# Group norm and head sums of a recurrent layer moved to channels on partitions, in a fused four-layer kernel on 8 cores

## Chip, cores, metric

One Trainium2 chip, 8 cores, no communication between them. The batch of 16 is split, two sequences per core. The metric is the device time of the slowest core in microseconds. A profile is one execution, read on its slowest core.

## The reference

Input x is 16 x 128 x 256 (sequence, tokens, channels), a context tensor has the same shape. Four layers follow one another: L0 cross attention with 32 query heads and layer norm, L1 cross attention over channels that gives a mean and a standard deviation, L2 cross attention with 16 heads and a gate, and L3, a recurrent layer, which is where the change lies:

```python
# L3, H = 32 heads of S = 8 channels
xn  = _ln(x, ln1_w, ln1_b);  sx = _token_shift(xn, state[:, i1])
...
w = exp(-exp(time_decay + tanh(x5[:, :, 1] @ decay_w1) @ decay_w2))
r, k, v = (x5[:, :, 3] @ Wr.T), (x5[:, :, 0] @ Wk.T), (x5[:, :, 2] @ Wv.T)
g = silu(x5[:, :, 4] @ Wg.T)
def step(s, rkvw):                       # one token
    a = k_t[:, :, :, None] * v_t[:, :, None, :]
    out = einsum('bhk,bhkd->bhd', r_t, u * a + s)
    return (a + w_t[:, :, :, None] * s, out)
att = outs                               # B x T x (H S)
m   = mean(a4, axis=-1);  var = mean((a4 - m) ** 2, axis=-1)      # over the 8 of a head
att = ((a4 - m) * rsqrt(var + EPS)) * gn_w + gn_b
x   = x + att * g @ Wo.T
# then a second norm, a second token shift and a gated feed-forward
```

## The kernel before

A core treats its two sequences as **lanes** 0 and 1. Each engine (`pe`, `act`, `dve`, `pool`) has a generator `sequence(c)` that issues lane c's work in pieces, one piece between two `yield`s; `turns` interleaves the two generators by the string of that engine in `ORDER` (a 0 or 1 advances that lane by one piece, a w in TensorE's string issues a keep-warm matmul on ones into a free PSUM bank). An engine's order is thus fixed: an instruction that waits holds all behind it, of either lane. Lanes have four PSUM banks each. All waits are semaphores, counted by name with `at(name, k)`.

L3 has channels on partitions (two halves of 128, `n`) and tokens along the row, so that the recurrence over tokens is a scan along the row. `A3[c][:, d]` holds the state for value component d (8 of them). In pairs i = 0 to 3 of two components, VectorE multiplies the values by the keys (L1460) and scans (L1464); POOL multiplies pairs 0 to 2 by r (L1168), VectorE pair 3 (L1479). What goes around that:

- **Repeated values.** v comes out of TensorE with tokens on partitions (`to_tokens`, L357). ScalarE writes it four times, each time two components repeated eight times (`repeat_values`, L850, 128x512), and TensorE transposes four blocks of each (`values_of_two`, L759) so that each of a head's eight channels has the value of component d.
- **Head sums.** `sums_of_two` (L789) adds the eight channels of a head with GSEL, 128x32, each component in another 32-column part of the array; u r k goes the same way (L791). ScalarE copies the sums (`SUMS`, L850), TensorE transposes them (L798).
- **Group norm**, tokens on partitions, ten VectorE instructions each waiting for the one before: bonus (L1488), sum (L1490), mean (L1492), difference (L1493), square (L1494), variance (L1495), times gate (L1497), then after ScalarE's square root (L1074) reciprocal (L1500), product (L1501), bias (L1502). POOL has multiplied the gate by gn_w and gn_b (L1174, L1176).
- TensorE transposes y (L370), ScalarE copies it (L850), TensorE projects it (`o3`, L357), VectorE adds the residual (`X4`, L1505), takes the norm, and after TensorE's and ScalarE's part the second token shift (`SX`, L1425). The feed-forward (fk3, fr3, fv3) and the store follow.

The mixing before it (`MAA`, L730) gives the five mixed inputs `X5` (`x53` on POOL, L1163); L744 is the decay's second matmul, L1469 the product r u k, L1473 the gate.

## Time and profile before

| | |
|---|---|
| median of 3 runs | 170.2 us (170.04 to 170.33) |
| the profiled execution, its own time | 170.19 us |
| span of its slowest core (2) | 168.4 us |
| spans of the eight cores | 167.0 to 168.4 us |
| mean granted TensorE clock | 0.977 to 0.98 |
| busy: TensorE, VectorE, ScalarE, POOL | 142.7, 122.5, 92.0, 40.8 us |

The span runs from the first to the last instruction of the core; the execution's own time holds 1.79 us more. Busy shares are averages over four layers with different limits, so that the stage around the change has to be looked at by itself. In the profile's rows PE is TensorE, PEld its weight loads, DVE VectorE, ACT ScalarE and POOL GpSimd. A row such as `134.87 1.56 DVE PROB L1464` gives start, length, engine, the tile written and the line.

### The profile page before, as it was taken

What the parts mean: (1) busy time and instruction counts of PE and PEld (TensorE: products, weight loads), DVE (VectorE), ACT (ScalarE), POOL (GpSimd) and SP (SyncE); (2) the same over time, 40 slices, a digit from 0 to 9 for tenths busy, and PEclk for the clock granted to TensorE, in tenths of its full rate; (3) what the DMA queues carried; (4) which work ended last, traced back from release to release, by engine and by line L of the source; (5) the groups of instructions that cost most, each with busy time, mean ns of one, the idle gap of its engine ahead of it and who ended that gap; (6) DMA issues with size and microseconds to landing.
All of it is one profiled execution on the core that took longest, in us unless ns stands there. A gap on an engine that the chain in (4) does not pass through costs nothing.

```text
span 168.4 us, 3158 instructions; the slowest of 8 cores (167.0 to 168.4 us)
## 1 busy us (share of the span) xinstructions
PE 142.7 (85%) x1228; PEld 86.5 (51%) x1240; DVE 122.5 (73%) x255; ACT 92.0 (55%) x191; POOL 40.8 (24%) x75
## 2 busy tenths in 40 slices
PE   6989988989989899999967888889999843986972
PEld 2665654656545444433444555478886621432751
DVE  5069999647899999710159875667799999978762
ACT  2259799976832656898777266316616451026210
POOL 8500010001000000484000000116359470340640
PEclk9999999999999999999999999999999996599999
DMA  5999991000000000000000000000000000000001
GB/s 159 157 288 278 345 301 30 0 2 0 4 0 0 4 0 0 0 4 0 4 0 0 0 4 0 0 6 2 2 0 0 4 0 0 0 0 0 0 4 62
DMA packets 3749, 6.99 MB, mean 42 GB/s; under 512 B 1203, under 2 KB 2451, under 8 KB 3478
## 3 DMA queue, kind: packets, MB, share of 16 engines
q1 hardware_dynamic: 3444, 6.75, 14.1%
q8 instruction: 10, 0.16, 0.4%
q10 hardware_dynamic: 290, 0.04, 0.2%
q14 instruction: 5, 0.04, 0.1%
...
## 4 chain that ended last, share of the span: by engine, by line
PE 45%; DVE 35%; ACT 8%; issue 6%; POOL 3%; POOLq 0%; DVEq 0%; ACTq 0%
PE PB L357 11%; PE PB L841 7%; DVE NM L1339 5%; DVE NM L1253 5%; PE PB L573 4%; PE PB L381 4%; PE PB L580 4%; DVE PROB L1464 3%; PE PB L730 3%; PE PB L386 2%; ACT PROB L980 2%; DVE PROB L1460 2%; POOL KT L1182 2%; ACT L857 2%; PE PB L676 1%
## 5 line engine op out<-in xcount | busy, mean ns | idle before, releaser
L841 PE MATMUL PB<-OPEN 128*128 128x512 bf16 (+1 forms) x101 | 28.3, 365 | 2.3 <-DVE ONES L1194 1.5
L980 ACT ACTIVATE PROB<-PB 128x512 f32<-128x512 f32 x32 | 17.8, 598 | 5.3 <-PE PB L573 5.2
L1127 POOL TENSOR_TENSOR RSTD<-VE,NHALF 128x1 f32<-128x1 f32 x6 | 3.5, 583 | 66.8 <-DVE VE L1222 66.8
L1339 DVE TENSOR_REDUCE NM<-PB 128x4 f32<-128x1024 f32 x16 | 18.7, 1217 | 0.3 <-PE PB L556 0.2
L841 PEld LDWEIGHTS PB<-OPEN 128*128 128x128 bf16 x112 | 10.0, 101 | 12.1 <-issue 6.5
L850 ACT ACTIVATE PB<-M 128x512 f32<-128x512 f32 (+1 forms) x18 | 14.0, 789 | 2.4 <-PE PB L393 2.2
L850 ACT ACTIVATE QN<-PB 128x512 f16<-128x512 f32 (+2 forms) x14 | 7.4, 536 | 14.5 <-PE PB L789 5.8
L1168 POOL TENSOR_TENSOR PROB<-PROB,OTT 128x512 f32<-128x512 f32 x6 | 8.9, 1490 | 12.3 <-DVE PROB L1464 12.3
L1464 DVE TENSOR_TENSOR_SCAN PROB<-WS,PROB 128x512 f32<-128x512 f32 x8 | 11.1, 1382 | 0.3
L850 ACT ACTIVATE OTT<-PB 128x512 f32<-128x512 f32 (+1 forms) x16 | 8.4, 523 | 4.1 <-PE PB L357 2.2
L928 ACT ACTIVATE PROB<-PB 128x512 f32<-128x512 f32 x16 | 9.3, 595 | 2.0 <-PE PB L463 1.7
L573 PE MATMUL PB<-QT,KT 27*128 27x256 f16 x64 | 9.8, 273 | 0.2
L1253 DVE TENSOR_REDUCE NM<-PB 128x8 f32<-128x1024 f32 x8 | 9.5, 1218 | 0.0
L580 PE MATMUL PB<-PROB,V 128*32 128x256 f32 x128 | 8.6, 385 | 0.8 <-ACT PROB L980 0.8
L381 PE MATMUL PB<-IDH,QN 128*128 128x128 f16 x96 | 7.1, 219 | 2.4 <-DVE QN L1228 1.5
L1361 DVE RECIPROCAL RS<-PB 128x32 f32<-128x32 f32 x2 | 0.7, 358 | 11.6 <-PE PB L386 11.6
L357 PE MATMUL PB<-PROB,W 128*128 128x128 f32 (+2 forms) x56 | 8.2, 283 | 0.1
L386 PE MATMUL PB<-ID,OTT 128*128 128x128 f32 x40 | 6.2, 282 | 2.4 <-ACT OTT L850 2.4
L857 ACT ACT_TABLE_LOAD x5 | 6.4, 1283 | 3.2 <-issue 3.1
L850 ACT ACTIVATE KN<-PB 128x512 f16<-128x512 f32 (+1 forms) x10 | 6.0, 599 | 3.8 <-PE PB L357 3.4
L1163 POOL TENSOR_TENSOR PROB<-PROB,XNT 128x256 f32<-128x256 f32 x8 | 6.9, 884 | 4.2 <-DVE PROB L1442 4.1
L381 PEld LDWEIGHTS PB<-IDH,QN 128*128 128x128 f16 x96 | 5.7, 97 | 4.1 <-DVE QN L1347 1.5
...
## 6 DMA issues: line engine op xcount, KB each, us to landing
...
W<-in_wall SPq DMA_DIRECT2D x1, 1024.0 KB, 11.0
...
```

Of the source, the lines that this page charges most:

```text
L357: last = mm(dst, lhs[n], weights[n], start=(n == 0 and not biased), stop=(n == len(lhs) - 1 and bias is None))
L381: last = pe.transpose(dst[:, P * n:P * n + P], src[:, P * n:P * n + P], IDH[:, :])
L386: last = pe.transpose(bank(k + n // 4)[:, P * (n % 4):P * (n % 4) + P], OTT[:, c, piece, :], ID[:, :])
L573: last = mm(bank(u % 2)[:, D * k:D * k + D], KT1[rows_, c, 4 * k + tt_, :], QT[rows_, c, tt_:8:4, :], start=True, stop=True)
L580: last = mm(PB[32 * jj:32 * jj + 32, 4 * c + 2 + tt_ // 2, D * (tt_ % 2):D * (tt_ % 2) + D], V1[:, c, H1 * half + 4 * tt_ + jj, :], PROB[: ...
L841: mm(free, OPEN[:, 0:P], OPEN[:, 0:free.shape[-1]], start=True, stop=True)
L850: return act.activation(o, a, ACT.Copy, scale=scale)
L857: act.activation(IDLE_ACT[:, n:n + 1], ONES[:, 0:1], function)
L980: act.activation(PROB[:, c, u % 8, :], bank(u % 2), ACT.Exp).then_inc(sem["exp_done1"], 1)
L1253: dve.tensor_reduce(NM[:, c, :].rearrange("p (k g) -> p g k", g=4)[:, g0:g0 + 2, 4 * half:4 * half + 4], pair(2 - 2 * (n % 2)).rearrange(" ...
L1339: dve.tensor_reduce(NM[:, c, 16 * a + 8 * p:16 * a + 8 * p + 8].rearrange("p (t u) -> p u t", u=4)[:, j0:j0 + 2, :], pair(2 * (n % 2)).rea ...
L1464: dve.tensor_tensor_scan(run, flat(WS[:, c]), run, 0.0, ALU.mult, ALU.add).then_inc(sem["sc3"], 1)
```

## The change

Values, sums, gate and norm stay with channels on partitions to the end.

- v and g are projected by `to_channels`. The values are repeated by TensorE: one matmul of a constant 128x128 matrix per component (`SEL`, now 18 such matrices), 256 columns, instead of transposes of ScalarE's copies.
- The sums use constants that repeat the sum over all eight channels and subtract the head's mean at once: all eight components add up in one PSUM region. The bonus (v times the sum of r u k) is a product on VectorE (`BON`) between two matmuls.
- The variance is ScalarE's square and two matmuls of 16 columns, the square root as before, then the reciprocal is copied over eight columns (`RB`) and transposed. gn_w and gn_b are columns (`HG`), applied by ScalarE (`GW`, `GB`). The bias part goes through Wo by itself, added in PSUM.
- The constants are loaded in the last DMA on SP's queue (128x2304 instead of 128x48), and the row constants shrink.
- The four strings of `ORDER` are new, for all layers.

```diff
-BC = {"gamma0": 0, "beta0": 1, "gnw": 2, "gnb": 3}
+BC = {"gamma0": 0, "beta0": 1}
...
-    "dve": "000001001100010001100110010111101100110000100001001011010101111111111100010101000101111010010110001000011010011010011111001101011101000111",
+    "dve": "0000010011000100011001100101111011001100001000010001110101011111111111000101010010101111001001101000110001100001011110101010101101011011011100",
...
-                to_tokens(bank(0)[:, 0:D], "v3", X5[c][:, MIX["v"]]).then_inc(sem["v3_p"], 1)
+                to_channels(bank(0)[:, 0:D], "v3", X5[c][:, MIX["v"]]).then_inc(sem["v3_p"], 1)
...
                 def values_of_two(i):
-                    name, k = VREP3[i]
-                    pe.wait_ge(sem[name], at(name, k))
+                    if i == 0:
+                        pe.wait_ge(sem["vch3"], at("vch3", 1))
                     if i >= 2:
                         pe.wait_ge(sem["a3"], i - 1)
-                    for n in range(2 * NC):
-                        last = pe.transpose(bank(1 + i % 2)[:, P * n:P * n + T], VREP[c][i][:, P * n:P * n + P], ID[:, :])
+                    for d in range(2):
+                        last = mm(bank(1 + i % 2)[:, D * d:D * d + D], SEL[:, 2 * i + d, :], KV3[c][:, 1, :], start=True, stop=True)
...
+                pe.wait_ge(sem["ruk3"], at("ruk3", 1))
+                pe.wait_ge(sem["gt3"], at("gt3", 1))
+                mm(bank(3)[:, 0:D], SEL[:, 2 * S3 + 1, :], flat(RUK[:, c]), start=True, stop=True).then_inc(sem["ruks3"], 1)
+                yield
                 def sums_of_two(i):
                     pe.wait_ge(sem["pr3"], at("pr3", i + 1)) if i < 3 else pe.wait_ge(sem["pr3_last"], at("pr3_last", 1))
-                    if i == 2:
-                        pe.wait_ge(sem["ruk3"], at("ruk3", 1))
                     for d in (2 * i, 2 * i + 1):
-                        j, half = d % 4, d // 4
-                        dst = PB[32 * j:32 * j + 32, 4 * c + 3 * half, 0:D]
-                        last = mm(dst, GSEL[:, 16:48], flat(A3[c][:, d]), start=True, stop=(d != 4))
-                        if d == 4:
-                            last = mm(dst, GSEL[:, 0:32], flat(RUK[:, c]), start=False, stop=True)
-                    if i % 2:
-                        last.then_inc(sem[("sums3", "sums3b")[i // 2]], 1)
-                def sums_to_tokens(half):
-                    pe.wait_ge(sem["sums3_sb"], at("sums3_sb", half + 1))
-                    for n in range(NC):
-                        last = pe.transpose(bank(1)[:, D * n + P * half:D * n + P * half + P],
-                                            SUMS[c][:, D * half + P * n:D * half + P * n + P], ID[:, :])
-                    last.then_inc(sem[("att3_t", "att3_tb")[half]], 1)
-                pe.wait_ge(sem["values3"], at("values3", 1))
+                        last = mm(bank(0)[:, 0:D], SEL[:, S3 + d, :], flat(A3[c][:, d]), start=(d == 0), stop=(d == S3 - 1))
+                    return last
                 sums_of_two(0)
                 yield
                 sums_of_two(1)
                 yield
-                pe.wait_ge(sem["gt3"], at("gt3", 1))
+                pe.wait_ge(sem["bon3"], at("bon3", 1))
+                mm(bank(0)[:, 0:D], SEL[:, 2 * S3, :], BON[c], start=False, stop=False)
+                yield
                 sums_of_two(2)
                 yield
-                pe.wait_ge(sem["a3"], 3)
-                sums_to_tokens(0)
-                yield bank(0)
-                sums_of_two(3)
-                yield bank(0)
-                sums_to_tokens(1)
+                sums_of_two(3).then_inc(sem["sums3"], 1)
+                yield bank(1)
+                pe.wait_ge(sem["gw3"], at("gw3", 1))
+                for n in range(NC):
+                    mm(bank(2)[:, 0:D], GB[c][:, P * n:P * n + P], wcol("o3", n), start=(n == 0), stop=False)
+                yield bank(1)
+                pe.wait_ge(sem["sq3"], at("sq3", 1))
+                for n in range(NC):
+                    last = mm(bank(3)[:, 16 * n:16 * n + 16], SQ[c][:, P * n:P * n + P], SEL[:, 2 * S3 + 1, 0:P:S3], start=True, stop=True)
+                last.then_inc(sem["gvar3"], 1)
+                yield bank(1)
+                pe.wait_ge(sem["grs3"], at("grs3", 1))
+                for n in range(NC):
+                    last = pe.transpose(bank(1)[:, P * n:P * n + P], RB[c][:, P * n:P * n + P], ID[:, :])
+                last.then_inc(sem["rb3"], 1)
                 yield bank(0)
                 pe.wait_ge(sem["y3"], at("y3", 1))
-                turn_two(0, Y[c]).then_inc(sem["y3_t"], 1)
-                yield bank(1)
-                pe.wait_ge(sem["yt3_sb"], at("yt3_sb", 1))
-                to_tokens(bank(0)[:, D:2 * D], "o3", YT[c]).then_inc(sem["y3_o"], 1)
-                yield bank(2)
+                for n in range(NC):
+                    last = mm(bank(2)[:, 0:D], YT[c][:, n, :], wcol("o3", n), start=False, stop=(n == NC - 1))
...
-                def repeat_values(i):
-                    return copy(VREP[c][i].rearrange("p (d h k) -> p d h k", d=2, k=S3),
-                                values[:, 2 * i:2 * i + 2, :, None].broadcast_to([P, 2, H3, S3]))
                 act.wait_ge(sem["v3_p"], at("v3_p", 1))
-                repeat_values(0).then_inc(sem["vrep3"], 1)
+                copy(KV3[c][:, 1, :], bank(0)[:, 0:D]).then_inc(sem["vch3"], 1)
...
+                act.wait_ge(sem["gt3"], at("gt3", 1))
+                for k, tile in enumerate((GW[c], GB[c])):
+                    for n in range(NC):
+                        last = act.activation(tile[:, P * n:P * n + P], GT[c][:, P * n:P * n + P], ACT.Copy, scale=HG[:, c, n, k:k + 1])
+                last.then_inc(sem["gw3"], 1)
+                yield
                 load_table(ACT.Sqrt)
+                act.wait_ge(sem["sums3"], at("sums3", 1))
+                act.activation(SQ[c], bank(0)[:, 0:D], ACT.Square).then_inc(sem["sq3"], 1)
...
-                tt(GB[c], GT[c], BCR[:, BC["gnb"], :], ALU.mult).then_inc(sem["pool"], 1)
-                pool.wait_ge(sem["pool"], own("pool"))
-                tt(GT[c], GT[c], BCR[:, BC["gnw"], :], ALU.mult).then_inc(sem["gw3"], 1)
...
+                    if i == 2:
+                        dve.wait_ge(sem["ruks3"], at("ruks3", 1))
+                        tt(BON[c], KV3[c][:, 1, :], bank(3)[:, 0:D], ALU.mult).then_inc(sem["bon3"], 1)
...
-                then(tt(att, KV3[c][:, 1, :].rearrange("p (n h d) -> p n h d", h=16, d=S3),
-                        sums[:, :, 16:32, 4:5].broadcast_to([P, NC, 16, S3]), ALU.mult))
-                then(tt(att, att, sums[:, :, 0:16, :], ALU.add))
-                then(dve.tensor_reduce(G8[:, c, 0, :], h3(ATT[c]), X_AXIS, ALU.add))
-                then(stt(h3(DD[c]), b8(G8[:, c, 0, :]), -1.0 / S3, h3(ATT[c]), ALU.mult, ALU.add))
-                then(tt(SQ[c], DD[c], DD[c], ALU.mult))
-                dve.tensor_reduce(G8[:, c, 1, :], h3(SQ[c]), X_AXIS, ALU.add).then_inc(sem["gvar3"], 1)
+                dve.wait_ge(sem["sq3"], at("sq3", 1))
                 dve.wait_ge(sem["gw3"], at("gw3", 1))
-                then(tt(ATT[c], DD[c], GT[c], ALU.mult))
+                then(tt(ATT[c], bank(0)[:, 0:D], GW[c], ALU.mult))
                 yield
                 dve.wait_ge(sem["gstd3"], at("gstd3", 1))
-                then(dve.reciprocal(G8[:, c, 2, :], G8[:, c, 2, :]))
-                then(tt(h3(Y[c]), h3(ATT[c]), b8(G8[:, c, 2, :]), ALU.mult))
-                tt(Y[c], Y[c], GB[c], ALU.add).then_inc(sem["y3"], 1)
+                then(dve.reciprocal(G8[:, c, 2, :], G8[:, c, 1, :]))
+                dve.tensor_copy(RB[c].rearrange("p (h d) -> p h d", d=S3),
+                                G8[:, c, 2, :, None].broadcast_to([P, H3, S3])).then_inc(sem["grs3"], 1)
+                yield
+                dve.wait_ge(sem["rb3"], at("rb3", 1))
+                tt(flat(YT[c]), ATT[c], bank(1)[:, 0:D], ALU.mult).then_inc(sem["y3"], 1)
                 yield
                 dve.wait_ge(sem["y3_o"], at("y3_o", 1))
-                tt(X4[:, c, :], bank(0)[:, D:2 * D], X3[:, c, :], ALU.add).then_inc(sem["x4"], 1)
+                tt(X4[:, c, :], bank(2)[:, 0:D], X3[:, c, :], ALU.add).then_inc(sem["x4"], 1)
...
-    gsel = np.repeat(np.eye(16, 48, k=16, dtype=np.float32), S3, axis=0)
+    same = np.kron(np.eye(16, dtype=np.float32), np.ones((S3, S3), np.float32))
+    of = np.arange(P) % S3
+    pick = [same * (of == d)[:, None] for d in range(S3)]
+    centred = [same * ((of == d)[None, :] - 1.0 / S3) for d in range(S3)]
+    sel = cat(pick + centred + [ident - same / S3, same], axis=1).astype(np.float32)
```

What the new strings do, in three places. **TensorE, last layer, around lane 0's first pair of values (L759, in the new file L758).** The new file's line numbers differ a little: L357 is now L356, L730 L729, L841 L840. MAA rows are mixing matmuls (here lane 1's, ten in all), `PROB,W 128x128 x4` is a projection, `96x128` and `64x128` lane 1's mixing input, L841 keep-warm, L743 the decay; before:

```order
L357 MATMUL PB<-PROB,W 128x128 x4
L759 MATMUL PB<-ID,QN 128x128 x4
L841 MATMUL PB<-OPEN 128x512
L357 MATMUL PB<-PROB,W 128x128 x4
L841 MATMUL PB<-OPEN 128x512
L357 MATMUL PB<-PROB,W 96x128 x2
L357 MATMUL PB<-PROB,W 64x128 x2
L759 MATMUL PB<-ID,KN 128x128 x4
L841 MATMUL PB<-OPEN 128x512
L759 MATMUL PB<-ID,QN 128x128 x4
L730 MATMUL PB<-XXT,MAA_0 128x128 x6
L730 MATMUL PB<-XXT,MAA_1 128x128 x4
```

and now (two rows of `XXT` of lane 1 stand ahead of the first row of `OTT,SEL`, which is lane 0's first pair of values):

```order
L356 MATMUL PB<-PROB,W 128x128 x4
L356 MATMUL PB<-PROB,W 96x128 x2
L356 MATMUL PB<-PROB,W 64x128 x2
L743 MATMUL PB<-WD,DEC 128x128 x2
L356 MATMUL PB<-PROB,W 128x128 x4
L729 MATMUL PB<-XXT,MAA_0 128x128 x6
L729 MATMUL PB<-XXT,MAA_1 128x128 x2
L758 MATMUL PB<-OTT,SEL 128x256 x2
L356 MATMUL PB<-PROB,W 128x128 x4
L758 MATMUL PB<-OTT,SEL 128x256 x4
L729 MATMUL PB<-XXT,MAA_1 128x128 x2
```

Lane 0's first values stood ahead of lane 1's mixing; now they stand behind eight of its ten matmuls.

**VectorE, around lane 0's group norm.** Before, from lane 1's second scan on (L1469 is lane 1's r u k):

```order
L1464 SCALAR_TENSOR_TENSOR PROB<-WS,PROB 128x512
L1488 TENSOR_TENSOR KT<-OTT,PB 128x256
L1490 TENSOR_TENSOR KT<-KT,PB 128x256
L1492 TENSOR_REDUCE G<-KT 128x32
L1493 SCALAR_TENSOR_TENSOR KT<-G,KT 128x256
L1494 TENSOR_TENSOR PROB<-KT 128x256
L1495 TENSOR_REDUCE G<-PROB 128x32
L1497 TENSOR_TENSOR KT<-KT,V 128x256
L1500 RECIPROCAL G<-G 128x32
L1501 TENSOR_TENSOR V<-KT,G 128x256
L1502 TENSOR_TENSOR V<-V 128x256
L1469 SCALAR_TENSOR_TENSOR RUK<-OTT,SMALL 128x128 x2
```

and now, from lane 1's third pair on (gate product L1472, reciprocal, copy and final product L1480 are lane 0's; the bonus product L1461, the fourth pair and the last product L1467 are lane 1's):

```order
L1444 TENSOR_TENSOR PROB<-PB,OTT 128x4x127
L1448 SCALAR_TENSOR_TENSOR PROB<-WS,PROB 128x512
L1472 TENSOR_TENSOR KT<-PB,V 128x256
L1461 TENSOR_TENSOR QN<-OTT,PB 128x256
L1475 RECIPROCAL G<-G 128x32
L1476 COPY KT<-G 128x256
L1444 TENSOR_TENSOR PROB<-PB,OTT 128x4x127
L1448 SCALAR_TENSOR_TENSOR PROB<-WS,PROB 128x512
L1480 TENSOR_TENSOR V<-KT,PB 128x256
L1467 TENSOR_TENSOR PROB<-PROB,OTT 128x512
```

The ten steps in one block have become single steps among lane 1's third and fourth pair.

**TensorE at the same place**, now, from lane 0's last two sum pairs on (L758 is lane 1's fourth pair of values; L782 and L797 are lane 1's bonus; L805 is the bias part's projection, L809 the variance, L814 the transposed reciprocal and L819 the output projection, lane 0's up to L819 and lane 1's behind it; L789 are sums, lane 0's in the first row, lane 1's below):

```order
L789 MATMUL PB<-PROB,SEL 128x256 x4
L805 MATMUL PB<-W,V 128x256 x2
L758 MATMUL PB<-OTT,SEL 128x256 x2
L809 MATMUL PB<-SEL,PROB 128x16 x2
L782 MATMUL PB<-RUK,SEL 128x256
L789 MATMUL PB<-PROB,SEL 128x256 x4
L797 MATMUL PB<-QN,SEL 128x256
L814 MATMUL PB<-ID,KT 128x128 x2
L789 MATMUL PB<-PROB,SEL 128x256 x2
L819 MATMUL PB<-W,V 128x256 x2
L789 MATMUL PB<-PROB,SEL 128x256 x2
L805 MATMUL PB<-W,V 128x256 x2
```

The sums are whole 128-column matmuls, and none of the keep-warm matmuls (L840) is left in this part.

## Rows read from the trace of the kernel before

**Rows 1.** Windows of the last layer: busy us (instructions) by engine, granted clock, DMA.

```profile
108.00:136.00 28.00, 26.28 (x181) 20.41 (x183) 23.62 (x43) 12.16 (x33) 13.75 (x13) 1.00 0.01 2
...
136.00:142.00 6.00, 1.32 (x8) 0.93 (x10) 5.62 (x13) 1.70 (x3) 2.73 (x3) 0.87 0.00 0
...
142.00:148.00 6.00, 6.00 (x24) 2.47 (x25) 5.90 (x9) 0.77 (x2) 1.27 (x1) 0.57 0.00 0
```

**Rows 2.** Chain of waits: start us, us, engine, tile, line; lane 0's group norm.

```profile
136.47 0.43 DVE KT L1488
...
137.83 0.94 DVE KT L1493
...
138.79 0.84 DVE PROB L1494
...
141.38 0.42 DVE V L1502
```

**Rows 3.** Timeline, VectorE, lane 1: start us, us, instruction.

```profile
146.98 0.69 DVE L1479 TENSOR_TENSOR PROB<-PROB,OTT 128x512 f32<-128x512 f32 x1
...
150.26 0.41 DVE L1488 TENSOR_TENSOR KT<-OTT,PB 128x256 f32<-128x256 f32 x1
...
156.81 0.42 DVE L1505 TENSOR_TENSOR X<-PB,X 128x256 f32<-128x256 f32 x1 [0.35 <-PE PB L357]
...
160.29 0.43 DVE L1425 TENSOR_TENSOR SX<-XNT 128x256 f32<-128x256 f32 x1
```

**Rows 4.** Timeline, TensorE, scores of layer 2.

```profile
96.61 0.62 PE L668 MATMUL PB<-QT,KT 51*128 51x128 f16 x12
...
97.48 0.62 PE L652 MATMUL PB<-KT,QT 49*128 49x128 f16 x16
```

**Rows 5.** Timeline, start of lane 0's mixing and of its first value pair.

```profile
111.49 2.05 PE L730 MATMUL PB<-XXT,MAA 97*128 97x128 f32 x16 [0.52 <-ACT XXT L1029]
...
118.28 0.69 DVE L1460 TENSOR_TENSOR PROB<-PB,OTT 128x508 f32<-128x508 f32 x1 [0.97 <-ACT OTT L850]
```

**Rows 6.** DMA issues and traffic: KB, us to landing; GB/s in 40 slices.

```profile
W<-in_wall SPq DMA_DIRECT2D x1, 1024.0 KB, 11.0
...
GB/s 159 157 288 278 345 301 30 0 2 0 4 0 0 4 0 0 0 4 0 4 0 0 0 4 0 0 6 2 2 0 0 4 0 0 0 0 0 0 4 62
```

**Rows 7.** Groups and timeline, ScalarE's repeats; a POOL product.

```profile
L850 ACT ACTIVATE QN<-PB 128x512 f32<-128x512 f32 x4 | 2.4, 598 | 1.2 <-PE PB L357 1.2
...
144.60 1.27 POOL L1168 TENSOR_TENSOR PROB<-PROB,OTT 128x512 f32<-128x512 f32 x1 [5.25 <-DVE PROB L1464]
```

**Rows 8.** Timeline and groups, TensorE: prices of matmuls.

```profile
118.06 1.05 PE L357 MATMUL PB<-PROB,W 128*128 128x128 f32 x8
...
121.43 2.40 PE L730 MATMUL PB<-XXT,MAA 97*128 97x128 f32 x20
...
127.34 0.63 PE L789 MATMUL PB<-PROB,GSEL 128*32 128x256 f32 x4
...
143.91 2.08 PE L357 MATMUL PB<-W,V 128*128 128x256 f32 x4
...
163.15 1.13 PE L357 MATMUL PB<-W,KT 128*128 128x256 f32 x4 [0.45 <-POOL KT L1184]
...
164.11 1.03 PE L357 MATMUL PB<-W,KN 128*128 128x256 f32 x4
...
L789 PEld LDWEIGHTS PB<-PROB,GSEL 128*32 128x32 f32 x32 | 1.2, 120 | 3.0 <-issue 2.1 <-POOL PROB L1168 0.8
```

**Rows 9.** Timeline and groups, VectorE: copies and scans.

```profile
112.43 0.16 DVE L1418 COPY XNT<-SMALL 128x2 f32<-128x2 f32 x1
...
119.00 1.22 DVE L1464 TENSOR_TENSOR_SCAN PROB<-WS,PROB 128x512 f32<-128x512 f32 x1
...
130.51 1.17 DVE L1418 COPY XNT<-SMALL 128x2 f32<-128x2 f32 x1
...
L1464 DVE TENSOR_TENSOR_SCAN PROB<-WS,PROB 128x512 f32<-128x512 f32 x8 | 11.1, 1382 | 0.3
```

70 lines of the change are left out of this document (26 added, 44 removed), and 8 rows, old and new, of the table SIGNALS.

## The prediction

> **What bounds the kernel now.** I read the windows first, then the chain of waits, then the timeline from 94 us on. The windows [rows 1] show the last layer in stages. From 108 to 136 us TensorE is busy for 26.28 of 28 us and VectorE for 23.62: both are close to full. From 136 to 142 us VectorE is busy for 5.62 of 6 us and TensorE for only 1.32. This is lane 0's group norm: ten VectorE instructions that each wait for the one before, while lane 1's last two scans stand behind them in VectorE's fixed order. In that hole the clock granted to TensorE falls to 0.87 and then to 0.57 of 2.4 GHz, near the 1.2 GHz level, from 142 to 148 us. The chain of waits [rows 2] runs through the same instructions: last scan pair, first step of the norm, last step.
>
> Lane 0's norm holds VectorE from 136.47 to 141.80 us, 5.33 us; two of its ten steps, at 137.83 and 138.79, are stretched. Lane 1 follows: its last product on VectorE ends at 146.98 + 0.69 = 147.67 us, its norm starts at 150.26, its residual add at 156.81 and its token shift at 160.29 us [rows 3]. From that shift to the end of the span, 168.40, are 8.11 us that the change leaves alone. So I ask only one thing: when does lane 1's second shift (SX, L1425) start in the new kernel?
>
> **Upstream.** Layers 0 to 2 compute the same; only the order moves. The one place that I price is at 96 us [rows 4]. Before, lane 0's scores (L668) start at 96.61 and lane 1's (L652) at 97.48; now lane 1's stand first, so lane 0 is about 0.5 us later and lane 1 0.9 us earlier. Followed down through ScalarE's exponentials and the output projections, lane 0's XM comes 0.7 us later, but TensorE was then waiting behind lane 1's output projection anyway: the first mixing matmul moves from 111.49 [rows 5] to about 111.7. The other moves (keep-warm matmuls, lane 0's mask chain first on POOL) I cost at nothing, because reductions on VectorE and exponentials on ScalarE hide them; if that cover is gone I allow 0.7 us on either side. The constants grow from 24 KB to 1.18 MB in the last DMA of the SP queue. A transfer of 1 MB landed 11.0 us after its issue, the traffic is over after the seventh of 40 slices, about 29 us [rows 6], and the last layer waits on it only after 97 us, so even twice that costs nothing.
>
> **What each engine gains and pays, per lane.** VectorE loses ten steps, 5.33 us in lane 0, and gains six: the bonus product, the gate product, the reciprocal, its copy over eight columns, the final product, and a tiny scaling of the weights: at 0.45 us for 256 columns (0.43 and a wait of 0.02, [rows 2]) some 2.3 us. ScalarE loses four repeats of 0.6 us [rows 7] and three copies, and gains a square and four 128-column scalings, less than that; it is not the bound. POOL loses two 256-column products. TensorE pays. A pair of 128x256 matmuls takes 0.96 us from start to start (163.15 to 164.11, [rows 8]). Each of four value pairs replaces four transposes, each of four sum pairs replaces a packed pair of 0.63, and new are three single or small steps and the beta projection, against two transposed pairs fewer. That is about +3.5 us per lane.
>
> **The sum.** I lay the new order out with those prices. For TensorE I use: pair 0.96, four 128x128 matmuls 1.0 (1.05 in the row), mixing matmul 0.22 (ten, as twenty records, in 2.40 with their neighbours overlapping), single 0.5 [rows 8]. The two-matmul decay steps take 0.58, half a four-matmul projection and one wait.
>
> First stretch, from 111.7 until lane 0's bonus sum (RUK times SEL): 20 mixing matmuls 4.4, a transposed pair 0.3, four decay steps 2.3, lane 1's xxx 1.1, six projections 6.0, lane 0's four value pairs 3.85, the bonus sum 0.5: 18.5 us, end at 130.2. TensorE never waits here. VectorE reaches this point earlier and waits: lane 0's first value pair now stands behind eight mixing matmuls of lane 1 and ends near 121.3, where before the product after it started at 118.28 [rows 5].
>
> Second stretch on VectorE from 130.2: bonus product 0.45, fourth pair of lane 0 (product 0.69 and scan 1.22, [rows 5, 9]) 1.9, first and second pair of lane 1 3.8, lane 0's last product 0.65, RUK and gate 1.0, third pair 1.9, gate product 0.45: done at 140.4. On TensorE from 130.2: nine pairs 8.65, two projections 2.0, two bonus sums 1.0, the variance 0.35: 12.0, lane 1's bonus sum is out at 142.2. TensorE is later by 1.8 us and sets the pace. Then VectorE does 4.25 us (bonus product, reciprocal, copy, fourth pair of lane 1, final product of lane 0, last product): lane 1's last product ends at 146.5, against 147.67, a gain of 1.2.
>
> Third stretch, lane 1 alone. Lane 0's output projection first, 146.1 to 147.05; last sum pair 0.96; beta projection 0.96 (ScalarE's square beside it); variance 0.35; square root 0.35; reciprocal 0.4; copy 0.45; transposed pair 0.5; final product 0.5; output projection 1.0: 152.5. VectorE is then in lane 0's shift until 153.05, so that long. Before it was 156.81: a gain of 3.75, of which 2.6 is the shorter chain (9.14 us before, 6.55 now). After it, lane 0's last projections and lane 1's transposes share TensorE in a less direct order; I give back 0.25.
>
> The sum is -3.5 us. The profiled execution took 170.19 us, 1.79 more than its span, and the median of the runs shown is 170.2, the same. **170.2 - 3.5 = 166.7 us.**
>
> **Unknown prices.** No row shows a single 128x256 matmul against a constant, 128 columns wide. The nearest rows are the pair at 0.96 and the packed 32-column pair at 0.63, which bounds it from below; above, each may pay the wait called issue that stands before the packed ones (3.0 us over eight, 0.4 each, [rows 8]). I take 0.96, whose shape it is. Thirteen such pairs lie on the path to 142.2.
>
> The copy of the reciprocals I take at 0.43. The rows show that a copy between two places of SBUF can be held: two columns took 0.16 us at 112.43 and 1.17 at 130.51, while POOL was in one of its products [rows 9]. The Trainium skill (SBUF — State Buffer, Who interferes with whom) says that such a copy takes a pair of ports shared with GpSimd for its whole length, whoever starts first. By that rule the trace agrees in kind. By the sum the copy costs 0.43; held by a POOL product of 1.27 us [rows 7] each of two copies could cost up to 1.7, and the total would be up to 2.5 us higher. In my layout POOL's last product ends before either copy, so I leave it out of the sum.
>
> **The rivals.**
> 1. TensorE keeps up better. If pairs start back to back at 0.85, thirteen save 1.4 us, and half a microsecond more comes from the sums in the tail: about 164.8. For it: other waits in TensorE's queue are already satisfied when reached. Against: 0.96 is measured with nothing awaited.
> 2. The copies and products are held by POOL (the port rule above): 166.7 + 1.3 to 2.5, about 168.7. For it: eight scans average 1.38 us where a free one is 1.22 [rows 9]. Against: POOL loses four products, and VectorE has 1.8 us of slack before 142.2.
> 3. Slower: TensorE becomes the bound in earnest. Its place is the run of pairs from 119.9 to 142.2, its price the 0.4 us issue gap on each: 13 x 0.4 = 5.2, to 171.9. It decides from a pair of 0.96 + 3.5 / 13 = 1.23 us. At the lower clock a projection of this shape took 2.08 [rows 8], which would do the same; against that, TensorE has no hole left in which the clock fell before.
> 4. Nothing gained: lane 0's later start and a less favourable order above 108 us eat the 3.5. About 170.2.
>
> **How the numbers follow.** The forecast (165.5 to 168) has 0.55, rival 1 0.19, rival 2 0.10, rival 4 0.05, rival 3 0.11. A measurement of this kernel can tell about 0.2%, 0.34 us, from no change. Faster: 0.55 + 0.19 + 0.10 = 0.84; same 0.05; slower 0.11. The range reaches down past rival 1 by the 0.7 us of upstream, to 163.9, and up past rival 2, to 169.4; outside it lie rivals 3 and 4 and a little of rival 1, 0.2 in all.
>
> **What would show it.** In the profile after: TensorE busy almost without a hole from 112 to 146 us and its clock near 1.0 from 136 to 148; lane 0's first scan near 122 us, some 3 later than before; VectorE waiting for TensorE before each bonus product; lane 1's last product ending near 146.5, its residual add at 153 and its shift at 156.8. SEL pairs well above 1.2 us from start to start, or a bonus product not preceded by a wait, would prove the layout wrong.

## The result and the profile after

| | before | changed |
|---|---|---|
| median of the runs beside each other | 170.15 us (170.04 to 170.33) | 164.87 us (164.76 to 165.14) |
| ratio to before | | 0.9689, 95% interval 0.9675 to 0.9703 |
| profiled execution: span of the slowest core | 168.4 (core 2) | 163.0 (core 3) |
| profiled execution: mean granted clock of the cores | 0.977 to 0.98 | 1.000 |

The change makes the kernel 5.3 us faster. The forecast was 166.7, its range 163.9 to 169.4; the first rival gave 164.8.

The windows of the changed kernel answer to [rows 1] (window, length, then busy us and instructions of PE, PEld, DVE, ACT, POOL, the granted clock, DMA):

```profile
108.00:136.00 28.00, 27.92 (x187) 24.15 (x188) 22.98 (x45) 8.08 (x26) 13.57 (x13) 1.00 0.01 2
136.00:142.00 6.00, 6.00 (x32) 5.33 (x31) 5.90 (x10) 3.79 (x10) 2.54 (x2) 1.00 0.00 0
142.00:148.00 6.00, 5.47 (x28) 4.12 (x26) 4.91 (x13) 0.73 (x3) 0.57 (x2) 1.00 0.00 0
```

TensorE is busy for 33.92 of the 34 us from 108 to 142, where it had a hole of 4.6 us before, and VectorE for 28.88, where it had 29.24. TensorE is now full, and VectorE, from lane 0's first product on (121.19), waits for another engine only once, for the 0.79 us shown below, until lane 1's last product ends at 144.93. The clock is 1.00 in all three windows.

The timeline of VectorE in the changed kernel (start, us, then the instruction and, in brackets, its idle time before and who ended it), from lane 0's bonus product to lane 1's shift, and under it POOL's last product:

```profile
129.75 0.42 DVE L1461 TENSOR_TENSOR QN<-OTT,PB 128x256 f32<-128x256 f32 x1 [0.79 <-PE PB L782]
...
130.80 1.53 DVE L1448 TENSOR_TENSOR_SCAN PROB<-WS,PROB 128x512 f32<-128x512 f32 x1
...
135.38 1.58 DVE L1448 TENSOR_TENSOR_SCAN PROB<-WS,PROB 128x512 f32<-128x512 f32 x1
136.89 1.60 DVE L1453 SCALAR_TENSOR_TENSOR RUK<-OTT,SMALL 128x128 f32<-128x128 f32 x2
...
141.02 0.42 DVE L1461 TENSOR_TENSOR QN<-OTT,PB 128x256 f32<-128x256 f32 x1
...
141.74 0.43 DVE L1476 COPY KT<-G 128x256 f32<-128x256 f32 x1
...
144.25 0.68 DVE L1467 TENSOR_TENSOR PROB<-PROB,OTT 128x512 f32<-128x512 f32 x1
145.56 0.42 DVE L1483 TENSOR_TENSOR X<-PB,X 128x256 f32<-128x256 f32 x1 [0.62 <-PE PB L819]
...
151.07 0.41 DVE L1483 TENSOR_TENSOR X<-PB,X 128x256 f32<-128x256 f32 x1
...
154.73 0.43 DVE L1407 TENSOR_TENSOR SX<-XNT 128x256 f32<-128x256 f32 x1 [0.15 <-ACT XNT L1021]
```

```profile
140.75 1.27 POOL L1156 TENSOR_TENSOR PROB<-PROB,OTT 128x512 f32<-128x512 f32 x1 [2.42 <-DVE PROB L1448]
```

The first bonus product (L1461, lane 0) waits 0.79 us for TensorE; the second (lane 1, 141.02) has no bracket, so it waited for nothing. The residual add of lane 1 is at 151.07, against 156.81 in [rows 3]. TensorE in the same stretch:

```profile
111.34 1.09 PE L729 MATMUL PB<-XXT,MAA 97*128 97x128 f32 x8
...
129.12 0.59 PE L782 MATMUL PB<-RUK,SEL 128*128 128x256 f32 x2
129.55 1.03 PE L758 MATMUL PB<-OTT,SEL 128*128 128x256 f32 x4
130.41 1.03 PE L789 MATMUL PB<-PROB,SEL 128*128 128x256 f32 x4
131.27 1.05 PE L356 MATMUL PB<-PROB,W 128*128 128x128 f32 x8
132.16 1.93 PE L758 MATMUL PB<-OTT,SEL 128*128 128x256 f32 x8
...
139.94 0.68 PE L782 MATMUL PB<-RUK,SEL 128*128 128x256 f32 x2
140.45 1.89 PE L789 MATMUL PB<-PROB,SEL 128*128 128x256 f32 x8
...
144.39 1.13 PE L819 MATMUL PB<-W,V 128*128 128x256 f32 x4 [0.53 <-DVE V L1480]
145.36 1.03 PE L789 MATMUL PB<-PROB,SEL 128*128 128x256 f32 x4
```

Rows of TensorE overlap (129.55 + 1.03 is later than the next start, 130.41), so the price of a pair is the distance of starts, not the length: 130.41 - 129.55 = 0.86 where nothing is awaited, and 145.36 - 144.39 = 0.97 behind a wait.

**Where 5.4 us of span went.** Three points split it, the first mixing matmul, the end of lane 1's last product (start and length of its row) and lane 1's residual add:

| us | before | changed | difference | forecast |
|---|---|---|---|---|
| start to first mixing matmul | 111.49 | 111.34 | -0.15 | +0.2 |
| to the end of lane 1's last product | 36.18 | 33.59 | -2.59 | -1.4 |
| to lane 1's residual add | 9.14 | 6.14 | -3.00 | -2.6 |
| to the end of the span | 11.59 | 11.93 | +0.34 | +0.25 |

The second line is taken below as **the middle**, since it leaves out how early a core begins: in the eight cores of the changed kernel's profile the first mixing matmul lies between 110.75 and 111.34 us, the middle between 33.58 and 33.63.

### The profile page after: what moved, and what is told of

Same layout as the page of the kernel before. It is cut to its first block, busy times and chain, and to the rows that moved or that the text cites. A ratio compares the mean times of both kernels' runs of the same rounds, so it can differ in the third digit from the quotient of the medians.

```text
span 163.0 us, 3187 instructions; the slowest of 8 cores (162.4 to 163.0 us)
## 1 busy us (share of the span) xinstructions
PE 146.1 (90%) x1263; PEld 94.5 (58%) x1263; DVE 116.6 (72%) x247; ACT 87.9 (54%) x187; POOL 38.3 (24%) x71
## 4 chain that ended last, share of the span: by engine, by line
PE 44%; DVE 19%; issue 15%; ACT 11%; DMA 4%; POOL 4%; POOLq 1%; ACTq 0%; DVEq 0%
PE PB L356 9%; PE PB L840 4%; DMA IDH<-in_ident_h 4%; PE PB L572 4%; PE PB L579 4%; DVE NM L1235 3%; PE PB L729 3%; PE PB L380 2%; PE PB L385 2%; ACT PROB L979 2%; PE PB L758 2%; DVE PROB L1444 2%; ACT PROB L927 2%; POOL KT L1164 2%; PE PB L470 1%
## 5 line engine op out<-in xcount | busy, mean ns | idle before, releaser
L840 PE MATMUL PB<-OPEN 128*128 128x512 bf16 (+1 forms) x107 | 28.5, 354 | 1.4 <-DVE OPEN L1175 1.4
L979 ACT ACTIVATE PROB<-PB 128x512 f32<-128x512 f32 x32 | 17.2, 603 | 5.0 <-PE PB L572 4.9
L840 PEld LDWEIGHTS PB<-OPEN 128*128 128x128 bf16 x107 | 9.1, 101 | 9.9 <-issue 5.8
L356 PE MATMUL PB<-PROB,W 128*128 128x128 f32 (+2 forms) x88 | 12.1, 282 | 0.1
L356 PEld LDWEIGHTS PB<-PROB,W 128*128 128x128 f32 (+2 forms) x88 | 10.4, 179 | 1.8 <-DVE PROB L1419 0.6
L1448 DVE TENSOR_TENSOR_SCAN PROB<-WS,PROB 128x512 f32<-128x512 f32 x8 | 10.5, 1308 | 0.3
L927 ACT ACTIVATE PROB<-PB 128x512 f32<-128x512 f32 x16 | 9.3, 598 | 2.0 <-PE PB L462 1.9
L572 PE MATMUL PB<-QT,KT 27*128 27x256 f16 x64 | 8.7, 273 | 0.7 <-ACT PROB L979 0.5
L758 PE MATMUL PB<-OTT,SEL 128*128 128x256 f32 x32 | 7.9, 380 | 0.0
L789 PE MATMUL PB<-PROB,SEL 128*128 128x256 f32 x32 | 7.9, 379 | 0.0
```

The costliest lines, as they stand in the source:

```text
L356: last = mm(dst, lhs[n], weights[n], start=(n == 0 and not biased), stop=(n == len(lhs) - 1 and bias is None))
L572: last = mm(bank(u % 2)[:, D * k:D * k + D], KT1[rows_, c, 4 * k + tt_, :], QT[rows_, c, tt_:8:4, :], start=True, stop=True)
L758: last = mm(bank(1 + i % 2)[:, D * d:D * d + D], SEL[:, 2 * i + d, :], KV3[c][:, 1, :], start=True, stop=True)
L840: mm(free, OPEN[:, 0:P], OPEN[:, 0:free.shape[-1]], start=True, stop=True)
L927: act.activation(PROB[:, c, u, :], bank(u % 2), ACT.Exp).then_inc(sem["exp_done0"], 1)
L979: act.activation(PROB[:, c, u % 8, :], bank(u % 2), ACT.Exp).then_inc(sem["exp_done1"], 1)
```

## Experiments

All were timed beside the kernel before, in sets at different times, in which its median was 170.11 to 170.18 us; the ratios are what compares. The middle is from each profile's slowest core. Over the eight cores of a profile it agrees within 0.05 us (only one core of e5 is 0.16 longer), so that differences of 0.1 us in it can be read, which the times themselves do not allow.

| run | median us | ratio to before (95%) | middle |
|---|---|---|---|
| kernel before | 170.15 | 1 | 36.18 |
| change | 164.87 | 0.9689 (0.9675 to 0.9703) | 33.59 |
| e1 TensorE +0.88 | 165.29 | 0.9720 (0.9707 to 0.9733) | 34.03 |
| e2 VectorE +0.45 | 165.19 | 0.9711 (0.9698 to 0.9724) | 33.93 |
| e3 old, two steps less | 169.49 | 0.9959 (0.9946 to 0.9972) | 35.72 |
| e4 old values | 165.76 | 0.9749 (0.9736 to 0.9762) | 34.39 |
| e5 norm in one block | 167.90 | 0.9868 (0.9849 to 0.9886) | 36.68 |
| e6 old, hole filled | 170.45 | 1.0007 (0.9993 to 1.0020) | 36.18 |
| e7 change, old front | 165.80 | 0.9735 (0.9717 to 0.9753) | 33.59 |
| e8 r u k moved | 164.64 | 0.9673 (0.9654 to 0.9692) | 33.17 |
| e9 tail reordered | 166.69 | 0.9809 (0.9787 to 0.9832) | 33.59 |
| e10 e8, gap used, and tail | 165.77 | 0.9754 (0.9730 to 0.9778) | 32.72 |
| e11 old, new front | 171.11 | 1.0058 (1.0038 to 1.0079) | 36.18 |
| e12 e10 without its tail | 164.26 | 0.9653 (0.9640 to 0.9666) | 32.73 |

### e1 and e2: who sets the pace

```diff
-    "pe": "...10000101111..."
+    "pe": "...100001wwww01111..."
```

> The changed kernel with four keep-warm matmuls more on TensorE, just behind lane 1's fourth value pair and ahead of lane 0's variance: about 0.88 us (two took 0.44 in the chain). Theory A, VectorE sets the pace from lane 0's bonus product to lane 1's last product: lane 1's bonus sum was out at 140.40 us and its bonus product began at 141.02 behind other VectorE work, so 0.6 of the 0.88 is slack and the time rises by 0.3, to 165.2. Theory B, the prediction's, TensorE sets the pace there: all 0.9 is paid, 165.8.

```diff
                 then(tt(ATT[c], bank(0)[:, 0:D], GW[c], ALU.mult))
+                if c == 0:
+                    then(tt(ATT[c], bank(0)[:, 0:D], GW[c], ALU.mult))
```

> The changed kernel with lane 0's gate product (256 columns) done twice on VectorE, 0.45 us more with its wait, same result. Theory A (VectorE sets the pace): all of it is paid, 165.3. Theory B (TensorE sets the pace): it goes into slack, 164.9.

The times are 165.29 and 165.19, near theory A's 165.2 and 165.3. Of 0.88 us on TensorE the middle pays 0.44, of 0.45 on VectorE 0.34. Rows of e1:

```profile
140.97 0.68 PE L782 MATMUL PB<-RUK,SEL 128*128 128x256 f32 x2
```

```profile
141.75 0.42 DVE L1461 TENSOR_TENSOR QN<-OTT,PB 128x256 f32<-128x256 f32 x1 [0.60 <-PE PB L782]
...
142.47 0.29 DVE L1476 COPY KT<-G 128x256 f32<-128x256 f32 x1
```

and of e2:

```profile
141.29 0.42 DVE L1461 TENSOR_TENSOR QN<-OTT,PB 128x256 f32<-128x256 f32 x1
```

In e1 lane 1's bonus product waits for TensorE and starts 0.78 us after the start of the bonus sum it waits for (141.75 - 140.97). In the change that sum starts at 139.94, so the product could have started at 140.72; VectorE came to it at 141.02. The slack of TensorE is thus 0.30 us, and not the 0.6 that the expectation took from an end of the sum at 140.40. Counted from the first mixing matmul (111.50 in e1, 111.15 in e2), the bonus product starts at 30.25 in e1 and at 30.14 in e2, in place of 29.68: 0.57 later, which is the load less the slack, and 0.46 later, which is the whole load. About 0.13 us comes back in both: lane 0's copy of the reciprocals (L1476) took 0.43 us in the change, where it started at 141.74 beside POOL's last product (140.75 to 142.02), and 0.29 in e1 and e2, where that product had ended. So VectorE is the bound from lane 0's bonus product on, and TensorE follows 0.30 us behind. Theory B falls with both: it asked for 165.8 in e1, and in e2 for a load that goes into slack.

### e3: what a step of the old norm cost

```diff
-                then(tt(ATT[c], DD[c], GT[c], ALU.mult))
...
-                then(tt(h3(Y[c]), h3(ATT[c]), b8(G8[:, c, 2, :]), ALU.mult))
-                tt(Y[c], Y[c], GB[c], ALU.add).then_inc(sem["y3"], 1)
+                tt(h3(Y[c]), h3(DD[c]), b8(G8[:, c, 2, :]), ALU.mult).then_inc(sem["y3"], 1)
```

> The kernel before, with two of the ten steps of the group norm left out on VectorE for both lanes (the product with the gate and the bias add; so the output lacks gate and bias). Theory A: the steps of lane 0 delay lane 1's scans one for one and those of lane 1 lie on its own chain, 4 x 0.45 = 1.8 us, 168.4. Theory C (the hole cost time through TensorE's fallen clock, and lane 0's steps are hidden beside it): only lane 1's two count, 0.9 us, 169.3.

The kernel leaves out the product with the gate and the bias. It gained 0.6 us, less than either theory said (1.8 and 0.9), though the interval of its ratio, 0.5 to 0.9 us, just reaches the second. The timeline of VectorE in e3 shows the missing part:

```profile
139.58 0.42 DVE L1495 TENSOR_REDUCE G<-PROB 128x32 f32<-128x256 f32 x1
140.46 0.35 DVE L1499 RECIPROCAL G<-G 128x32 f32<-128x32 f32 x1 [0.46 <-ACT G L1074]
```

The product with the gate stood in the time of ScalarE's square root. Without it, VectorE waits 0.46 us there. So of each lane's two steps one was free. In lane 0 the other is the 0.46 that the middle lost. In lane 1 the norm took 3.96 us in place of 4.41 from its first start to its end, but ScalarE's copy behind it then stood behind ScalarE's table load (1.28 us at 152.79 in the chain), and only 0.14 of it reached the residual add.

### e4: values in the old way

```diff
+                to_tokens(bank(0)[:, D:2 * D], "v3", X5[c][:, MIX["v"]])
                 to_channels(bank(0)[:, 0:D], "v3", X5[c][:, MIX["v"]]).then_inc(sem["v3_p"], 1)
...
-                    for d in range(2):
-                        last = mm(bank(1 + i % 2)[:, D * d:D * d + D], SEL[:, 2 * i + d, :], KV3[c][:, 1, :], start=True, stop=True)
+                    for n in range(2 * NC):
+                        last = pe.transpose(bank(1 + i % 2)[:, P * n:P * n + T], VREP[c][i][:, P * n:P * n + P], ID[:, :])
...
+                repeat_values(0).then_inc(sem["vrep3"], 1)
...
```

> The changed kernel with the values repeated in the old way: a second projection of v with tokens on partitions, ScalarE's four 512-column repeats and four transposes for each pair; sums, bonus and norm as in the change. TensorE: a pair of transposed values about 0.5 us against 0.86 for a SEL pair, so 4 x 0.36 = 1.4 us less per lane, and 0.86 more for the second projection. Theory A: the gain is in sums and norm, the repeated values by TensorE give nothing: 164.9, within 0.5. Theory D: the waits for ScalarE's repeats were what held the old kernel: at least 1.5 us slower than the change, 166.4 or more.

Slower by 0.9 us, between the two expectations. The middle is longer by 0.80. Rows of TensorE in e4, and under them of VectorE:

```profile
114.43 1.13 PE L357 MATMUL PB<-W,PROB 128*128 128x256 f32 x4
115.40 2.07 PE L357 MATMUL PB<-PROB,W 128*128 128x128 f32 x16
...
122.15 0.60 PE L760 MATMUL PB<-ID,KN 128*128 128x128 f32 x4
122.69 0.63 PE L760 MATMUL PB<-ID,QN 128*128 128x128 f32 x4
```

```profile
129.83 0.42 DVE L1473 TENSOR_TENSOR QN<-OTT,PB 128x256 f32<-128x256 f32 x1 [0.16 <-PE PB L784]
...
130.88 2.17 DVE L1460 TENSOR_TENSOR_SCAN PROB<-WS,PROB 128x512 f32<-128x512 f32 x1
```

Four transposes are cheaper for TensorE (0.54 from start to start) than a SEL pair (0.86). But with values in both layouts v is projected twice, another 0.97 us from 114.43, ahead of lane 0's first pair, whose scan starts 11.31 us after the first mixing matmul (111.27) in place of 10.58. Most of these 0.73 us go into the wait before lane 0's bonus product, 0.16 us in place of 0.79: it starts at 18.56 us in place of 18.41, 0.15 later. The other 0.64 of the middle's 0.80 comes one step on. Lane 0's last scan takes 2.17 us in place of 1.53, since POOL's products, which follow the later scans, end at 131.97 and not at 131.25 and so cover more of it. The repeated values by TensorE thus gain nothing in TensorE's work as such; they spare the second projection and what its delay brings about on VectorE and POOL. How much ScalarE's repeats add to the delay stays open.

### e5: the same work in one block

The steps L1472, L1475, L1476 and L1480 of lane 0 stand ahead of lane 1's r u k on VectorE:

```diff
 L1448 SCALAR_TENSOR_TENSOR PROB<-WS,PROB 128x512
+L1472 TENSOR_TENSOR KT<-PB,V 128x256
+L1475 RECIPROCAL G<-G 128x32
+L1476 COPY KT<-G 128x256
+L1480 TENSOR_TENSOR V<-KT,PB 128x256
 L1453 SCALAR_TENSOR_TENSOR RUK<-OTT,SMALL 128x128 x2
```

> The changed kernel, same instructions, but lane 0's steps of the norm on VectorE (product with the gate, reciprocal, copy, final product) in one block ahead of lane 1's r u k and its third and fourth pair, as in the order of before; TensorE's transposes and output projection of lane 0 and ScalarE's square root follow suit. Theory A (VectorE sets the pace, and the change gains since single steps fill the waits for ScalarE and TensorE): the block takes from 136.95 to about 142.1 us, 5.1 for 1.6 of work, lane 1's last product ends at 147.9 in place of 144.93, 3.0 later: 167.9. Rival E (fewer VectorE steps are the gain and their place does not matter): within 0.5 of the change, 165.4 at most.

167.9, as theory A gave it. VectorE in e5:

```profile
138.69 0.42 DVE L1472 TENSOR_TENSOR KT<-PB,V 128x256 f32<-128x256 f32 x1 [1.50 <-ACT PROB L1062]
140.74 0.35 DVE L1475 RECIPROCAL G<-G 128x32 f32<-128x32 f32 x1 [1.63 <-ACT G L1065]
141.13 0.29 DVE L1476 COPY KT<-G 128x256 f32<-128x256 f32 x1
141.95 0.42 DVE L1480 TENSOR_TENSOR V<-KT,PB 128x256 f32<-128x256 f32 x1 [0.53 <-PE PB L814]
142.29 0.61 DVE L1453 SCALAR_TENSOR_TENSOR RUK<-OTT,SMALL 128x128 f32<-128x128 f32 x2
```

Four steps of 1.5 us of work hold VectorE for 5.1 (from the end of lane 1's scan at 137.19 to 142.29), since three of them wait (1.50, 1.63 and 0.53 us) for ScalarE and TensorE, with all of lane 1 behind them. The middle is 36.68 us, longer than the 36.18 of the kernel before, although r u k, no longer beside a POOL product, takes 0.61 here and not 1.60. So in the middle the new content in the old place gains nothing; with the new steps, it is the interleaving that gains. The old steps among lane 1's work were not run. Their block left less to fill: from 136.47 to 141.80 VectorE was busy for 4.96 of 5.33 us.

### e6: the hole and the clock

```diff
-    "pe": "...00ww10w1..."
+    "pe": "...00ww1wwwwwwwwwwwwwwwwww0w1..."
```

> The kernel before with 18 keep-warm matmuls more on TensorE in the hole from 136.9 to 141.8 us. Theory A (VectorE is the path there and TensorE's clock only slows work beside it): the clock stays near 1.0, the time does not, 170.1 within 0.3. Rival C (the low clock from 142 to 148 us is part of what the change won back): 1 to 2.5 us faster, 167.6 to 169.1.

The windows of e6:

```profile
136.00:142.00 6.00, 5.25 (x29) 2.60 (x26) 5.62 (x13) 1.50 (x3) 2.74 (x3) 1.00 0.00 0
142.00:148.00 6.00, 4.74 (x28) 1.90 (x26) 5.86 (x9) 0.77 (x2) 1.27 (x1) 1.00 0.00 0
```

The clock is back at 1.00, lane 0's output projection takes 1.13 us in place of the 2.08 of [rows 8], and the time is the same within 0.2%. The middle is 36.18 us on the slowest core, as before, and at most 36.20 on the others. The low clock was a mark of the hole and cost nothing there: VectorE was the path beside it.

### e7 and e11: the order ahead of the last layer

```diff
-    "pe": new string
+    "pe": first 249 steps of the old string, then the new one from its step 249 on
```

The other strings are joined at 105 (ScalarE), 95 (VectorE) and 10 (POOL); e11 is the reverse, on the kernel before.

> The changed kernel with the old order of all engines from the start to the first mixing matmul of the last layer, and the new one behind. The first mixing matmul was at 111.49 before and 111.34 after. If the new strings gain nothing ahead of the last layer but that, 165.0; if keep-warm matmuls, masks or scores were worth more, 165.4 or above; below 164.6 if the new front costs.

> The kernel before, with the new order of all engines from the start to the first mixing matmul of the last layer, and its own behind. The profiles put the first mixing matmul at 111.49 before and 111.34 after. If the new strings ahead of the last layer gain only that: 170.0, within 0.3. If e7's 0.8 us belongs to them, and not to the seam (there VectorE's shift waited 1.05 us for ScalarE at 107.69): 169.4.

Both are slower than their base, by 0.9 and 1.0 us, and both tell of the seam. In e7 the middle is 33.59, the change's own, and most of its loss lies ahead: the first mixing matmul is at 111.54 us in the median over its cores, against 110.99 in the change, and VectorE's shift waits 1.05 us for a ScalarE instruction that the mixed order put late. In e11, which came in slower than both of its expectations, TensorE has a hole of 0.61 us at the seam and the next projection runs at the lower clock. This happened on five of its eight cores (granted clock 0.57 to 0.61 from 108 to 112 us), where the first mixing matmul is at 111.99 to 112.74; on the three that kept 1.00 it is at 110.92 to 111.35. Here the low clock did cost, about 1 us, since TensorE was the path. Rows of e7 (VectorE), then of e11 (TensorE):

```profile
108.74 0.43 DVE L1407 TENSOR_TENSOR SX<-XNT 128x256 f32<-128x256 f32 x1 [1.05 <-ACT XNT L1021]
```

```profile
108.53 2.08 PE L357 MATMUL PB<-W,OT 128*128 128x256 f32 x4 [0.61 <-ACT OT L850]
```

So what the new front is worth stays open. The median over the eight cores of one profile puts the first mixing matmul at 111.11 us before and 110.99 in the change.

### e8: VectorE beside POOL

```diff
+                    if i == 0 and c == 1:
+                        ruk()
                     dve.wait_ge(sem["a3"], i + 1)
...
                     if i == 1:
-                        dve.wait_ge(sem["r3"], at("r3", 1))
+                        if c == 0:
+                            ruk()
```

(`ruk` holds the lines that are taken out, and lane 1's step leaves VectorE's string.)

> The changed kernel with lane 1's product r u k (two VectorE instructions, 1.60 us at 136.89 beside a POOL product, 0.59 for lane 0 at 124.89 without one) moved between the product and the scan of its first pair, at about 132.9, where POOL is idle. Theory A, with a shared port as the reason for the 1.60: it takes 0.6 there, VectorE saves 1.0, and TensorE, with 0.3 to 0.6 to spare, takes over as the bound: 0.3 to 0.8 us faster, 164.1 to 164.6. If 1.60 has another reason, or if TensorE bounds: 164.9.

VectorE in e8 (L1443 is the product r u k, L1457 the scan), and under it POOL's two products beside these scans:

```profile
133.53 0.60 DVE L1443 SCALAR_TENSOR_TENSOR RUK<-OTT,SMALL 128x128 f32<-128x128 f32 x2
134.05 1.21 DVE L1457 TENSOR_TENSOR_SCAN PROB<-WS,PROB 128x512 f32<-128x512 f32 x1
...
138.30 0.67 DVE L1451 TENSOR_TENSOR PROB<-PB,OTT 128x508 f32<-128x508 f32 x1
139.01 1.49 DVE L1457 TENSOR_TENSOR_SCAN PROB<-WS,PROB 128x512 f32<-128x512 f32 x1
...
141.42 0.42 DVE L1468 TENSOR_TENSOR QN<-OTT,PB 128x256 f32<-128x256 f32 x1 [0.61 <-PE PB L782]
```

```profile
135.41 1.57 POOL L1156 TENSOR_TENSOR PROB<-PROB,OTT 128x512 f32<-128x512 f32 x1 [3.46 <-DVE PROB L1457]
138.14 1.28 POOL L1156 TENSOR_TENSOR PROB<-PROB,OTT 128x512 f32<-128x512 f32 x1 [1.16 <-DVE PROB L1457]
```

The product r u k takes 0.60 us without POOL, 1.60 beside it. VectorE thus saves 1.0, and 0.61 comes back as a wait for lane 1's bonus sum: TensorE takes over. The bonus product starts at 29.39 us behind the first mixing matmul (112.03) in place of 29.68, which is the slack of 0.30 read from e1, and lane 0's copy again takes 0.29 us, 0.14 less. That is the 0.42 by which the middle is shorter; the median is 0.23 us lower than the change's, with intervals that overlap. By the rule of the Trainium skill (SBUF — State Buffer, Who interferes with whom) a VectorE instruction with two inputs in SBUF contends with a GpSimd instruction that reads SBUF, one with at most one SBUF input, outside the two-port modes, does not. The rows agree: beside the same POOL product the one that reads PSUM took 0.67 us, its usual time, and the scan behind it, with both inputs in SBUF, 1.49 against 1.21.

### e9, e10 and e12: can it be better

e9 puts lane 1 first in the tail, e10 adds e8 and moves lane 0's bias projection into TensorE's gap, e12 keeps the tail of the change. The core of e9, then of e10 and e12:

```diff
+                (variance if c else bias_part)()
+                yield bank(1)
+                (bias_part if c else variance)()
...
                 shift(2, "ln2w", "ln2b", "sx4")
+                if c == 0:
+                    yield
...
-    "dve": "...0101101..."
+    "dve": "...01101010..."
-    "pe": "...111ww0ww11..."
+    "pe": "...111ww1w0ww1..."
```

```diff
-    "pe": "...001011110101..."
+    "pe": "...011011101001..."
...
                 last.then_inc(sem["rb3"], 1)
                 yield bank(0)
+                if c == 0:
+                    bias_part()
+                    yield bank(0)
```

> The changed kernel, same instructions, with lane 1's chain put first in the tail: lane 1's variance ahead of its bias projection on TensorE (0.86 us of it lay between the sums and the variance, while ScalarE's square takes 0.38), its reciprocal ahead of lane 0's normalization and its residual add ahead of lane 0's last two shift products on VectorE. If lane 1's chain sets the end (theory A): variance 0.4 earlier, reciprocal 0.4 to 0.7 earlier, residual add at about 150.4 in place of 151.07, 0.5 to 0.7 us faster, 164.2 to 164.4. If lane 0, now later by 0.6 to 1.2 us, or the table load of ScalarE (1.28 us from 147.94) sets it: within 0.2 of 164.9 or slower.

> The changed kernel with the tail of e9, lane 1's r u k moved as in e8, and on TensorE lane 0's bias projection moved from 137.9 us (where it held lane 1's bonus sum back) into the gap at 143.8 us ahead of lane 0's output projection; the same instructions as in the change. In e8 VectorE waited 0.61 us for lane 1's bonus sum; if TensorE was the bound there, this wait goes, lane 1's last sum pair ends 0.6 to 0.8 earlier, and with the tail its residual add comes at about 149.2 to 149.8: 163.2 to 163.9. If the two changes only trade one wait for another: as e8 and e9, 164.2 to 164.6.

> The changed kernel with the part of e10 up to lane 1's last product (its r u k where POOL is idle, lane 0's bias projection in TensorE's gap) and the tail of the change, whose order e9 and e10 had made worse: in them lane 1's normalization stood behind lane 0's feed-forward on VectorE, and from lane 1's residual add to its shift passed 5.45 us in place of 3.66. In e10 lane 1's last product ended 32.7 us after the first mixing matmul, in the change 33.6, in e8 33.2. If VectorE and TensorE have to be relieved together: 0.5 to 0.9 us faster than the change, 164.0 to 164.4, and faster than e8 (164.64). If the tail holds the end by itself: 164.6 to 164.9.

e9 lost 1.8 us, and e10 was slower than the change too. In e9 the variance came only 0.2 us earlier behind lane 1's last product, since TensorE now waited 0.47 us for ScalarE's square, which the bias projection had covered before. And lane 1's normalization (L1403) now stood behind lane 0's feed-forward steps (L1501), which waited for TensorE. VectorE in e9:

```profile
151.81 0.42 DVE L1490 TENSOR_TENSOR X<-PB,X 128x256 f32<-128x256 f32 x1 [0.38 <-PE PB L826]
...
155.23 0.29 DVE L1501 TENSOR_SCALAR KN<-PB 128x128 f32<-128x128 f32 x1 [1.25 <-PE PB L356]
...
155.76 0.41 DVE L1403 TENSOR_SCALAR XH<-X,MV,RSTD 128x256 f32<-128x256 f32 x1
...
157.26 0.42 DVE L1414 TENSOR_TENSOR SX<-XNT 128x256 f32<-128x256 f32 x1
```

From residual add to shift pass 5.45 us, in the change 154.73 - 151.07 = 3.66. e10 carries the same fault but a middle of 32.72, and e12, with the old tail, keeps this middle and is 0.6 us faster than the change (0.9653 against 0.9689, intervals apart). VectorE in e12:

```profile
140.34 0.42 DVE L1476 TENSOR_TENSOR QN<-OTT,PB 128x256 f32<-128x256 f32 x1
```

The wait of 0.61 that e8 had before the bonus product (here L1476) is gone. With both engines full, each had to be relieved: e8 alone gave 0.42 us of the middle, both together 0.86. TensorE's relief alone was not run.

## Why the prediction came out as it did

**Where the gain comes from: right.** The gain was placed in two parts, lane 0's block off lane 1's path and a shorter chain in lane 1, and both came: -2.59 and -3.00 us. e5 shows that the first part hangs on the interleaving. The sum gave the fallen clock no share, and e6 shows that it had none.

**First stretch: right, in part by luck.** 18.5 us was laid out from the first mixing matmul to lane 0's bonus sum; it was 129.72 (the chain's end of that sum) - 111.34 = 18.38. Two errors in it cancel: the four value pairs took 3.5 us in place of 3.85, the twenty mixing matmuls 4.7 in place of 4.4. Lane 0's first scan came at 121.92 against "near 122".

**Second stretch, TensorE: mis-sized.** 12.0 us was given to it from lane 0's to lane 1's bonus sum; from the end of the first at 129.71 to that of the second at 139.94 + 0.68 = 140.62 it was 10.9. The term is the SEL pair: 0.96 in the sum, 0.87 measured over the nine, which is 0.85 of the 1.1 us; the two projections (0.9 in place of 1.0) make 0.2. The prediction said of the 0.96 that it was "measured with nothing awaited". That was a misreading: of its two rows in [rows 8] the first, at 163.15, has a bracket, and a pair behind a wait costs about 0.1 us more. Another row of the kernel before had the free price of such a pair:

```profile
123.66 1.03 PE L357 MATMUL PB<-W,PROB 128*128 128x256 f32 x4
124.53 0.60 PE L759 MATMUL PB<-ID,KN 128*128 128x128 f32 x4
```

These are 0.87 us from start to start, in the same engine's timeline.

**Second stretch, VectorE: mis-sized the other way.** 10.2 us was laid out from lane 0's bonus product to lane 1's; it took 141.02 - 129.75 = 11.27. The sum had left out that r u k (1.0 us) and two scans (0.3 us each) would be held beside POOL; prices that were a little high elsewhere took 0.6 of this back.

**"TensorE sets the pace": wrong for lane 1.** With both sizes put right the order of the two engines turns round: TensorE would have let lane 1's bonus product start at 140.72, and VectorE came to it at 141.02. By the prediction's own sign, "a bonus product not preceded by a wait", its layout was wrong at this place. e1, e2 and e8 agree on it: VectorE is the bound, with TensorE 0.30 us behind. The rest of the middle, from lane 1's bonus product to the end of its last product, took 3.91 us in place of 4.25.

**Third stretch: a little long.** 6.55 us forecast, 6.14 measured, against 9.14. As forecast, VectorE was still in lane 0's shift when lane 1's output was there: the residual add at 151.07 waited for nothing. The 0.25 given back was 0.34.

**Upstream: wrong sign.** Lane 0's mixing was put 0.2 later and came 0.15 earlier; the difference of 0.35 is within what cores of one execution differ by, and e7 and e11 did not settle it.

**The rivals.** Rival 1 (pairs back to back at 0.85) had the right size of the pair, and its 164.8 us is what was measured. That it fits so closely is partly luck: it credited the pairs with 1.4 us, but the middle came out only 1.2 shorter than forecast, because VectorE took over as the bound, and 0.35 came from upstream, which this rival does not name. Rival 2 (held by POOL) was right that VectorE is held, 1.0 us on r u k and 0.3 on each of two scans, but had it on the wrong instructions. The copies lost little, 0.14 us on lane 0's (0.43 in place of 0.29) and nothing on lane 1's. POOL's last product did not end before the first copy, as the prediction had it, but 0.28 us into it. The kernel before paid such a price too, in the middle of its norm (0.94 and 0.84 in [rows 2], where 0.42 is usual). Rival 3 (an issue gap on each pair) is out: a pair took 0.86 us, far from its 1.23. Rival 4 (nothing gained) is out by 5.3 us.
